# Value biases spread by a selecting matmul instead of a DMA round trip, in a three-stage cross-attention kernel

### Which function is being tuned?

```python
x = x + tanh(gate) * gated_attention(x, layer_norm(ctx), mask)      # 16 heads of 16
for layer in (1, 2):                                                # 16 heads of 128, 256 context rows
    q, k, v = norm(x) @ wq + bq, ctx @ wk + bk, ctx @ wv + bv
    k, v = concat(k, bias_k), concat(v, bias_v)                     # one more key and value row
    x = x + softmax(q @ k.T / sqrt(128)) @ v @ wo + bo
return x + gelu(norm(x) @ w_fc1 + b_fc1) @ w_fc2 + b_fc2
```

### What does the change do?

The value-bias rows no longer go through DRAM. VectorE subtracts them, splits them into a high part (partitions 0 to 7) and a low part (32 to 39) of one 64-partition operand; GpSimd makes a 0/1 matrix `pick`; one matmul per quad sums the two chosen rows and spreads them over 128 output partitions, and ScalarE copies the bank to `beta`. The first two quads use banks of later stages, the others take a place in the rotation. The mask's load goes ahead of the query weights and its three VectorE operations ahead of the query masking; the first half of the first key split goes one step later; query rows and output biases are loaded later; the MLP weights too (w2 at step 7.5 instead of 5, w1 at 9 instead of 7). The context rows come in one transfer instead of two.

```diff
+V, K, Q, A, B = "V", "K", "Q", "A", "B"
+FIRST_FILL = [(B, 0), (B, 1)]
+GATED_FILL = {1: [(V, 0, 0)], 2: [(V, 0, 1)], 3: [(K, 0)], 4: [(K, 1)], 5: [(V, 1, 0), (B, 2)], 6: [(V, 1, 1)], 7: [(K, 2)],
+              8: [(B, 3), (K, 3)], 9: [(V, 2, 0)]}
...
+    0: [(K, 6)], 1: [(B, 4), (K, 7)], 2: [(B, 5), (K, 8)], 3: [], 4: [(K, 9)], 5: [(V, 4, 0)], 6: [(V, 4, 1)], 7: [(B, 6), (V, 5, 0)],
+    8: [(V, 6, 1)], 9: [], 10: [(B, 7)], 11: [], 12: [(K, 14)], 13: [(K, 15)], 14: [(V, 7, 0)], 15: [(V, 7, 1)],
-ACT_HI = {-12: [(V, 0, 0), (V, 0, 1)], -11: [(K, 0, 0)], -10: [(K, 0, 1)], -9: [(V, 1, 0)], -8: [(V, 1, 1)],
+ACT_HI = {-12: [(V, 0, 0), (V, 0, 1)], -10: [(K, 0, 0), (K, 0, 1)], -9: [(V, 1, 0)], -8: [(V, 1, 1)],
-POOL_LO = {-12: [(V, 0, 1)], -11: [(K, 0, 0)], -10: [(K, 0, 1)], -9: [(V, 1, 0)],
+POOL_LO = {-12: [(V, 0, 1)], -10: [(K, 0, 0), (K, 0, 1)], -9: [(V, 1, 0)],
...
 # SyncE
-            def load_beta(n):
-                if n >= 2:
-                    sp.wait_ge(v_add, TT * (n - 2) + TT)
-                if n == 0:
-                    sp.wait_ge(d_rows_out, 16)
-                src = beta_rows[n]
-                sp.dma_start(beta[:, n % 2, :], bass.AP(tensor=src.tensor, offset=src.offset,
-                                                        ap=[[0, P], [1, QW]])).then_inc(d_beta[n % 2], 16)
+            sp.dma_start(mask8[:, :], mask_rows).then_inc(d_mask, 16)
             sp.dma_start(flat(xt_raw[:, :, :]), x_t).then_inc(d_xt, 16)
...
-            sp.wait_ge(beta_done, 1)
-            sp.dma_start(beta_rows, beta_s[:, :]).then_inc(d_rows_out, 16)
             load_wv(0)
             load_wk(0)
             load_wv(1)
-            load_beta(0)
             load_wk(1)
-            load_beta(1)
             sp.dma_start(flat(w0o_s[:, :, :]), w0o).then_inc(d_w0o, 16)
-            sp.dma_start(x[:, :], x_rows).then_inc(d_x, 16)
...
-            later += [(5, load_w2), (7, load_w1)]
+            later += [(7.5, load_w2), (9, load_w1), (-7.5, load_x), (-4.5, load_rows)]
 # TensorE
+            def spread_beta(n):
+                dst = take_bank((B, n))[:, :] if n >= 2 else (o_ps, pt_ps)[n][:, :]
+                if n == 0:
+                    pe.wait_ge(pick_in, 2)
+                    pe.wait_ge(beta_lo, 1)
+                pe.matmul(dst, pick[:, n:n + 1].to_broadcast([B_ROWS, P]), betaHL[:, :],
+                          start=True, stop=True).then_inc(beta_mm, 1)
...
             gated_keys(0)
             gated_rows()
+            fill(FIRST_FILL)
 # ScalarE
+            def beta_copy(n):
+                act.wait_ge(beta_mm, n + 1)
+                if n >= 2:
+                    act.wait_ge(v_add, TT * (n - 2) + TT)
+                act.activation(beta[:, n % 2, :], ring_bank((B, n))[:, :] if n >= 2 else (o_ps, pt_ps)[n][:, :], ACT.Copy).then_inc(beta_cp, 1)
...
             gated_keys_hi(0)
+            fill_hi(FIRST_FILL)
             splits_hi(GATED_AT - 1)
 # VectorE
+            dve.tensor_tensor(beta_s, bv_s[:, 0, :], bv_s[:, 1, :], ALU.subtract).then_inc(beta_done, 1)
...
+            dve.tensor_copy(betaHL[0:QUADS, :], beta_s).then_inc(beta_hi, 1)
...
-            dve.wait_ge(q0_mm, 1)
-            mask_queries()
-            gated_keys_lo(0)
-
             dve.wait_ge(d_mask, 16)
             dve.tensor_copy(maskb[:, :], mask8[:, :]).then_inc(mask_s, 1)
...
+            dve.wait_ge(q0_mm, 1)
+            mask_queries()
+            dve.wait_ge(beta_hi, 1)
+            dve.tensor_tensor(betaHL[B_LOW:B_LOW + QUADS, :], beta_s, as_f32(betaHL[0:QUADS, :]),
+                              ALU.subtract).then_inc(beta_lo, 1)
+            gated_keys_lo(0)
```

More of the change, by code:

```diff
@@ L58 @@
 VSLOTS = 4
+B_LOW, B_ROWS = 32, 64
 PT_SLOTS = 4
@@ L75 @@
 G0 = HEADS // 2
-V, K, Q, A = "V", "K", "Q", "A"
-GATED_FILL = {1: [(V, 0, 0)], 2: [(V, 0, 1)], 3: [(K, 0)], 4: [(K, 1)], 5: [(V, 1, 0)], 6: [(V, 1, 1)], 7: [(K, 2)],
-              8: [(K, 3)], 9: [(V, 2, 0)]}
+V, K, Q, A, B = "V", "K", "Q", "A", "B"
+FIRST_FILL = [(B, 0), (B, 1)]
+GATED_FILL = {1: [(V, 0, 0)], 2: [(V, 0, 1)], 3: [(K, 0)], 4: [(K, 1)], 5: [(V, 1, 0), (B, 2)], 6: [(V, 1, 1)], 7: [(K, 2)],
+              8: [(B, 3), (K, 3)], 9: [(V, 2, 0)]}
 END_FILL = [
@@ L90 @@
 STEP_FILL = {
-    0: [(K, 6)], 1: [(K, 7)], 2: [(K, 8)], 3: [], 4: [(K, 9)], 5: [(V, 4, 0)], 6: [(V, 4, 1)], 7: [(V, 5, 0)],
-    8: [(V, 6, 1)], 9: [], 10: [], 11: [], 12: [(K, 14)], 13: [(K, 15)], 14: [(V, 7, 0)], 15: [(V, 7, 1)],
+    0: [(K, 6)], 1: [(B, 4), (K, 7)], 2: [(B, 5), (K, 8)], 3: [], 4: [(K, 9)], 5: [(V, 4, 0)], 6: [(V, 4, 1)], 7: [(B, 6), (V, 5, 0)],
+    8: [(V, 6, 1)], 9: [], 10: [(B, 7)], 11: [], 12: [(K, 14)], 13: [(K, 15)], 14: [(V, 7, 0)], 15: [(V, 7, 1)],
 }
-BETA_AT = {2: -8, 3: -5, 4: 0, 5: 1, 6: 7, 7: 9}
 GATED_AT = -(G0 + 3)
-ACT_HI = {-12: [(V, 0, 0), (V, 0, 1)], -11: [(K, 0, 0)], -10: [(K, 0, 1)], -9: [(V, 1, 0)], -8: [(V, 1, 1)],
+ACT_HI = {-12: [(V, 0, 0), (V, 0, 1)], -10: [(K, 0, 0), (K, 0, 1)], -9: [(V, 1, 0)], -8: [(V, 1, 1)],
           -7: [(K, 1, 0), (K, 1, 1)], -6: [(V, 2, 0), (V, 2, 1)], -5: [(K, 2, 0), (K, 2, 1)],
@@ L172, in build_program @@
         pt = sb("pt", [P, PT_SLOTS, 512])
+        bv_s, beta_s = pt[0:QUADS, 0:2, :], pt[0:QUADS, 2, :]
         wv_raw, wk_raw, wq_raw = [sb(n, [P, 2, KT * QW]) for n in ("wv_raw", "wk_raw", "wq_raw")]
@@ L178, in build_program @@
         woH, woL = sb("woH", [P, 2, QUAD, HID], F32R), sb("woL", [P, 2, QUAD, HID], F32R)
-        bv_s, beta_s = sb("bv_s", [QUADS, 2, QW]), sb("beta_s", [QUADS, QW])
         beta = sb("beta", [P, 2, QW])
-        beta_rows = nc.dram_tensor("beta_rows", (QUADS, QW), F32).ap()
+        betaHL, pick = sb("betaHL", [B_ROWS, QW], F32R), sb("pick", [B_ROWS, QUADS], F32R)
         kb_d = sb("kb_d", [P, LAYERS * HEADS])
@@ L213, in build_program @@
         res = sb("res", [P, HID])
-        d_crows = [sem(f"d_crows{t}") for t in range(TT)]
+        d_crows = sem("d_crows")
         d_xt, d_w0q, d_prm, d_ident, d_w0k, d_w0v, d_w0o = [
@@ L221, in build_program @@
             sem("d_" + n) for n in ("ct", "mask", "x", "rows", "w1", "w2", "out")]
-        d_wv, d_wk, d_wq, d_beta = [[sem(f"d_{n}{i}") for i in range(2)] for n in ("wv", "wk", "wq", "beta")]
-        d_bv, d_rows_out = sem("d_bv"), sem("d_rows_out")
+        d_wv, d_wk, d_wq = [[sem(f"d_{n}{i}") for i in range(2)] for n in ("wv", "wk", "wq")]
+        d_bv, beta_zero, beta_hi, beta_lo, beta_mm, beta_cp, pick_in = [
+            sem(n) for n in ("d_bv", "beta_zero", "beta_hi", "beta_lo", "beta_mm", "beta_cp", "pick_in")]
         d_wo = [sem(f"d_wo{h}") for h in range(2)]
@@ L283, in released @@
                 return f1_gelu, 2 * item[1] + 2
+            if item[0] == B:
+                return beta_cp, item[1] + 1
             if item[0] == V:
@@ L340, in load_wo, with load_x, load_rows @@
                 sp.dma_start(half(wo_raw, h), half(wo[n], h)).then_inc(d_wo[h], 16)
+            def load_x():
+                sp.dma_start(x[:, :], x_rows).then_inc(d_x, 16)
+            def load_rows():
+                sp.dma_start(flat(rows_b[:, :, :]), bass.AP(tensor=out_rows.tensor, offset=out_rows.offset,
+                                                            ap=[[0, P], [1, (LAYERS + 1) * HID]])).then_inc(d_rows, 16)
             def load_w1():
@@ L349, in load_w2 @@
                 sp.dma_start(flat(w2_s[:, :, :]), w2).then_inc(d_w2, 16)
-            for t in range(TT):
-                sp.dma_start(c_rows[:, t, :], ctx_rows[:, t * HID:(t + 1) * HID]).then_inc(d_crows[t], 16)
+            sp.dma_start(flat(c_rows[:, :, :]), ctx_rows).then_inc(d_crows, 16)
             sp.dma_start(ident[:, :], ident_in).then_inc(d_ident, 16)
-            sp.dma_start(flat(bv_s[:, :, :]), bv_rows).then_inc(d_bv, 16)
+            sp.dma_start(flat(bv_s), bv_rows).then_inc(d_bv, 16)
             sp.dma_start(prm[:, :], cols).then_inc(d_prm, 16)
+            sp.dma_start(mask8[:, :], mask_rows).then_inc(d_mask, 16)
             sp.dma_start(flat(xt_raw[:, :, :]), x_t).then_inc(d_xt, 16)
@@ L358, in _ @@
             sp.dma_start(flat(w0k_s[:, :, :]), w0k).then_inc(d_w0k, 16)
-            sp.dma_start(mask8[:, :], mask_rows).then_inc(d_mask, 16)
             sp.dma_start(flat(w0v_s[:, :, :]), w0v).then_inc(d_w0v, 16)
             sp.dma_start(flat(ct_raw[:, :, :]), ctx_t).then_inc(d_ct, 16)
-            sp.wait_ge(beta_done, 1)
-            sp.dma_start(beta_rows, beta_s[:, :]).then_inc(d_rows_out, 16)
             load_wv(0)
@@ L366, in _ @@
             load_wv(1)
-            load_beta(0)
             load_wk(1)
-            load_beta(1)
             sp.dma_start(flat(w0o_s[:, :, :]), w0o).then_inc(d_w0o, 16)
-            sp.dma_start(x[:, :], x_rows).then_inc(d_x, 16)
-            sp.dma_start(flat(rows_b[:, :, :]), bass.AP(tensor=out_rows.tensor, offset=out_rows.offset,
-                                                        ap=[[0, P], [1, (LAYERS + 1) * HID]])).then_inc(d_rows, 16)
```

(32 more changed lines are left out.)

### What did one profiled run look like?

How to read it: one execution, slowest core, us unless ns; L and a number is a source line. 1 busy time by engine, 2 the same in 40 slices (tenths; PEclk the granted TensorE clock), 3 DMA queues, 4 the chain that set the end, 5 groups by cost and what they waited for, 6 DMA issues and landing times.

```text
span 152.9 us, 3298 instructions; the slowest of 8 cores (148.1 to 152.9 us)
## 1 busy us (share of the span) xinstructions
PE 143.2 (94%) x1088; PEld 129.4 (85%) x1088; DVE 104.6 (68%) x328; ACT 101.3 (66%) x275; POOL 73.0 (48%) x78
## 2 busy tenths in 40 slices
PE   7788599999999999999979999999999999999992
PEld 7665368877778999999969989999999999979992
DVE  2448355876857569878298893757998998853471
ACT  3534655799778669879776767565979667636550
POOL 3404654389536009847595990001977966300000
PEclk9999758999999999999999999999999999999999
DMA  5889999999999237999894794003939322000000
GB/s 91 199 233 277 147 227 197 220 160 329 302 135 289 112 88 228 122 287 106 279 330 154 169 317 174 32 4 83 396 66 239 117 69 69 4 0 0 4 0 34
DMA packets 9265, 24.04 MB, mean 157 GB/s; under 512 B 1168, under 2 KB 2064, under 8 KB 8992
## 3 DMA queue, kind: packets, MB, share of 16 engines
q1 hardware_dynamic: 9248, 23.82, 61.0%
HBM read 23.67 MB, written 0.15 MB: 156 GB/s over the span
## 4 chain that ended last, share of the span: by engine, by line
PE 52%; DMA 22%; DVE 6%; ACT 5%; issue 5%; SPq 4%; POOL 3%; ACTq 0%; DVEq 0%
DMA wv_raw<-wv 11%; PE ring L434 6%; DMA wo_raw<-wo 6%; PE a_ps L586 6%; PE ring L268 6%; PE ring L270 6%; PE ring L269 6%; PE pt_ps L495 4%; ACT pr L719 4%; DVE pr L868 3%; DMA beta_rows<-beta_s 3%; DMA bv_s<-bv_rows 2%; PE ring L668 2%; PE o_ps L268 2%; PE o_ps L270 2%
## 5 line engine op out<-in xcount | busy, mean ns | idle before, releaser
L1086 POOL TENSOR_TENSOR woL<-wo_raw,woH 128x512 fp32r<-128x512 f32 x15 | 19.3, 1283 | 28.4 <-DVE woH L908 28.4
L1078 POOL TENSOR_TENSOR wvL<-wv_raw,wvH 128x512 fp32r<-128x512 f32 x15 | 19.9, 1335 | 13.3 <-ACT wvH L710 13.3
L1078 POOL TENSOR_TENSOR wkL<-wk_raw,wkH 128x512 fp32r<-128x512 f32 x16 | 20.7, 1308 | 7.2 <-ACT wkH L710 7.1
L868 DVE TENSOR_SCALAR_CACHE_REDUCE pr<-pr,rs 128x256 f32<-128x256 f32 x48 | 21.1, 477 | 0.8
L268 PE MATMUL ring<-ctxH,wkH 128*128 128x256 f32 x64 | 19.0, 297 | 0.0
L719 ACT ACTIVATE pr<-sc,nb 128x257 f32<-128x257 f32 x32 | 14.9, 476 | 4.4 <-DVE nb L861 4.2
L495 PE MATMUL pt_ps<-ident,pr 128*128 128x128 f32 x96 | 15.7, 288 | 2.3 <-DVE pr L868 2.1
L270 PE MATMUL ring<-ctxH,wkL 128*128 128x256 f32 x64 | 17.8, 279 | 0.0
L269 PE MATMUL ring<-ctxL,wkH 128*128 128x256 f32 x64 | 17.8, 279 | 0.0
L727 ACT ACTIVATE pt<-pt_ps 128x512 f32<-128x512 f32 x24 | 14.2, 592 | 5.0 <-PE pt_ps L495 4.9
L434 PE MATMUL ring<-hT,wq_raw 128*128 128x128 f32 x128 | 16.9, 275 | 0.0
(11 more groups left out here) (123 smaller groups left out, 375.7 us busy)
## 6 DMA issues: line engine op xcount, KB each, us to landing
wv_raw<-wv SPq DMA_DIRECT2D x8, 512.0 KB, 8.0
wk_raw<-wk SPq DMA_DIRECT2D x8, 512.0 KB, 8.2
wq_raw<-wq SPq DMA_DIRECT2D x8, 512.0 KB, 6.9
wo_raw<-wo SPq DMA_DIRECT2D x16, 256.0 KB, 5.3
beta<-beta_rows SPq DMA_DIRECT2D x8, 256.0 KB, 8.1
w_s<-w SPq DMA_DIRECT2D x2, 1024.0 KB, 9.7
w0o_s<-w0o SPq DMA_DIRECT2D x1, 512.0 KB, 12.6
rows_b<-out_rows SPq DMA_DIRECT2D x1, 384.0 KB, 14.0
```

Of the source, the lines that this page charges most:

```text
L868: t = dve.tensor_scalar(pr[:, s % 2, h, 0:SEQ], pr[:, s % 2, h, 0:SEQ], rs[:, s % 2, h:h + 1], None, ALU.mult, ALU.add, accum_out=told[:, ...
L1078: pool.tensor_tensor(half(flat(lo[:, n % WSLOTS]), h), half(raw[:, n % 2, :], h), as_f32(half(flat(hi[:, n % WSLOTS]), h)), ALU.subtract). ...
L1086: pool.tensor_tensor(half(flat(woL[:, n % 2]), h), half(wo_raw[:, :], h), as_f32(half(flat(woH[:, n % 2]), h)), ALU.subtract).then_inc(wo_ ...
```

### How fast was the old version?

| what | before |
|---|---|
| median of 3 runs | 154.99 us |
| profiled execution, slowest core's span | 154.69 us, span 152.9 us |
| spans of the 8 cores | 148.1 to 152.9 us |
| TensorE busy | 143.2 us (94%) |
| VectorE, ScalarE, GpSimd busy | 104.6, 101.3, 73.0 us |
| granted TensorE clock, 16 to 20 and 20 to 24 us | 0.67, 0.50 of full |
| bytes moved | 24.04 MB, mean 157 GB/s |
| chain that ended last | TensorE 52%, DMA 22%, VectorE 6%, ScalarE 5% |

### Faster or slower?

The kernel now needs 1.3% more time.

The changed kernel takes 157.03 us against 155.06 us (medians of 20 runs each): ratio 1.0129, 95% interval 1.0105 to 1.0153. It is slower, and lies above the range of the prediction. The medians are over all executions, while the ratio leaves out the slow ones (one half of the cores long at a lower clock, or over 1.5% above the fastest; 5 of the 20 after), of which the profiled execution after, at 158.04 us, is one.

The account below looks back on a forecast made before the run. The prediction took TensorE to bound the kernel where the change acts; charges of 2.0 us less credits of 4.0 us gave -2.0 us, 153.0 us, range 150.8 to 156.3 us.

Parts of the forecast that it names:

- TensorE's own cost: Eight added selecting matmuls at about 0.25 us each; six in the dense stretch charged 1.5 us.
- The first fill: Start of the kernel, first value fill: credited 1.2 us.
- the two first spreads: Two of the eight selecting matmuls, early, where TensorE waits anyway; not in the 1.5 us charged.
- sentence on the other side: First bias copies precede ScalarE's first weight split, await query masking; fill no sooner, slow stretch stays: 157.0 us; slower 0.20.
- ScalarE's later copies: Eight ScalarE evictions, 4.7 us, partly in the gated stage; 0.5 us charged for softmax work pushed back.
- The other credits: 0.7 us for mask off VectorE's path and first key split moved; 1.3 us for softmax-row waits.
- The slow passes: TensorE passes at 17 to 24 us, near half clock; fewer of them credited 0.8 us.

### Why was the prediction wrong?

**The main cause: one term of the sum, TensorE's own cost, was mis-sized.** A spread is the selecting matmul that puts one bias row into all 128 partitions. The prediction charged 0.25 us for each of six later spreads, 1.5 us in all, from the 0.23 us at which 512-column passes follow each other. With the six spreads left out the changed kernel took 152.88 instead of 157.03 us: they cost 4.1 us. Two parts of that were not in the sum:

- A 64-row matmul between 128-row ones does not follow them as closely as a 128-row one. From the transposes to the second pass of the next fill it is 0.61 us without a spread, 1.24 us with one of 64 rows, 0.85 us with one of 128 rows: 0.63 us against 0.24 us. The estimate of 0.25 us was right for a matmul that this kernel did not have. With the operand on 128 rows (zeros below) the kernel took 155.48 us, 1.6 us less.
- A spread takes a place in a rotation of three banks, so a fill behind it needs the bank of a fill that ran one place later. In the gated stage two fills stood so on every core. From the transposes to the fill it is 0.97 and 1.02 us on core 0 after, where the kernel before shows 0.41 and 0.36 us: 1.2 us in all. The waits stay with the spreads' copies left out. They stay with the operand on 128 rows too, and there the second spread's saving became a third wait of 0.39 us, so that stage won only 0.2 us.

The Trainium skill, page "TensorE: Matmul & The Clock Gate", section "Step-by-step: what each phase is for", says that the engine pulls a weight load ahead of running matmuls when their row groups do not conflict or the load goes to the background weight buffer, and that the row count does not matter to the load's time. The trace agrees between passes of 128 rows (a load at 56.70 us for a pass at 56.83 us) and for the length of the load (0.18 and 0.19 us); around the 64-row spread no load is ahead (load at 57.64 us, matmul at 57.65 us; next load and matmul both at 58.07 us), and which of the two conditions fails there no run shows.

**The first fill was credited 1.2 us sooner and came no sooner.** From the query projection to the first value fill it took 9.53 us instead of 8.67 us, and 8.74 and 9.16 us in two further kernels that do the same up to there. The prediction charged nothing for the two first spreads, since TensorE waits there anyway. But with the reordering alone and no spread the fill started after 8.04 us, so the spreads and what comes with them took 0.7 to 1.5 us; this was not isolated, for the bias loads differ too. Part of it the prediction had in its sentence on the other side: the two first copies stand on ScalarE ahead of the first weight split. Put behind it, they let that split start 0.58 us sooner on one core, measured from the key split ahead of it, and there it waited for its weight's transfer; over the cores the fill then started after 8.32 us. That the spread waits for VectorE's query masking was not the hold on that core: VectorE had the operand ready at 11.6 us (10.90 + 0.68 us), and TensorE reached the spread only at 13.14 us, after its value projection of the gated stage.

**ScalarE's later copies, charged within 0.5 us, cost nothing that shows.** With the six later copies left out the kernel took 157.18 us, the same as with them, and the stages were the same within 0.03 us. The sentence on the other side named 157.0 us, the time that came, but by way of such ScalarE delay and of spreads at 0.25 us: its number was met by another sum, by luck.

**The other credits, 2.0 us, were about right.** They were for the mask, the first key split and the softmax-row waits, the last of them by way of a wo load in the middle that the bias loads hold up. With the reordering alone (bias rows still loaded, MLP weights left where they were) the kernel took 153.26 us, 1.3% less than before; the stage from the first fill to norm 1 took 29.80 us instead of 30.46 us. The wait in the middle went with the bias loads: between norms 1 and 2 VectorE stood for a wo load on all eight cores before (0.3 to 3.2 us at the longest) and with the reordering alone (0.9 to 3.1 us), and on none after. With the late spreads out that stage takes 48.15 to 48.24 us on all cores, where before half of them took 49.4 us or more. So the reordering and the removed loads together bring about 2.2 us (152.88 against 155.06 us), the six later spreads take 4.1 us, and the whole lands 2.0 us above the kernel before.

**The slow passes, credited 0.8 us, were a matter of one core.** The prediction read them from the slowest core's profile, at half the clock from 17 to 24 us. Before, only that core of the eight had the low clock there, and its stage from the first fill to norm 1 took 33.03 us against a median of 30.46 us. After, one core, another one, had it there again, with 34.11 us against 31.40 us. The mean granted clock over the eight cores is 0.987 before and 0.989 after, so nothing was won.

### What carries over to other kernels?

Where TensorE has no gaps, a matmul added to save a transfer is priced by the time from the instruction before it to the second one behind it, and not by its column count: give it the same number of rows as its neighbours, and count the bank it takes from the rotation. The transfers it replaces were worth less than that: their removal ended the wait for a wo load in the middle, some 1.2 us of that stage on half of the cores, against 4.1 us for the six spreads. The reordering that came along paid by itself (153.26 us). What a move costs depends on what else is queued: the later MLP weights cost 4.3 us beside the bias loads (157.55 against 153.26 us), with VectorE standing 2.3 to 5.3 us on every core, and without the bias loads VectorE stood for wo loads behind them on three of the eight cores only, at most 2.0 us at a time. And a slow stretch in the slowest core's profile is worth a look at the other cores before it is credited: here seven of eight did not have it there.

### What did the runs show of the hardware?

- A 64-row matmul of 512 columns between 128-row matmuls took 0.60 to 0.63 us of TensorE's time at five places, a 128-row one with twice the operand 0.24 us; the weight loads on both sides of the 64-row one did not overlap, with 0.17 and 0.24 us of idle ahead of them that, at the place shown, no semaphore explains.
- Repeating one weight column over 128 output columns cost nothing that shows: the load took 0.19 us, as any other of 128 rows.
- One 256 KB load, 5.1 us in the median of its run, took 12.15 us behind 1 MB and two smaller loads (512 and 256 KB) issued within the 2.8 us ahead of it, and 5.3 us of that became a wait.
- The stretch at half the TensorE clock (0.50, 1.2 GHz) lay at different times on the eight cores of one execution, and one or two cores had none.
